# First stage: the split into parts runs half a batch behind the projections, and GpSimd makes the next tile's sine product ahead of each third part

## What was changed

In the step of half n, the engines now work on the projections of n and on the split of n - 1. TensorE turns block j of half n - 1 behind the queries and keys of tile j of half n, and the next input and the values follow. VectorE puts the subtraction of one block of half n - 1 behind each sum into `roped`, which has two buffers now. ScalarE does the whole split of n - 1 before it copies the turned input of half n + 1 out of PSUM, and within a block it waits for the subtraction before it goes to the next. GpSimd makes the sine product of tile j + 1 before the third part of block j. The sine product is one instruction of 512 elements with swapped neighbours (an inner step of -1) instead of two of 256. The stores of the parts move half a batch later, and the last half's split follows the loop.

```diff
 # TensorE
-            def turn_roped(n, k):
+            def turn_roped(n, k, u):
+                pe.wait_ge(roped_set, JT * (n + 1))
                 at_least(pe, rest_set, M * n + k - 1)
...
                 for j in range(JT):
                     queries_keys(n, u, j)
-                values(n, u)
+                    if not first(b, u):
+                        turn_roped(n - 1, j, 1 - u)
                 if not (last and u == 1):
                     turn(b + u, 1 - u)
-                pe.wait_ge(roped_set, JT * (n + 1))
-                for k in range(M):
-                    turn_roped(n, k)
+                values(n, u)
             batches(pe, body)
+            for k in range(M):
+                turn_roped(2 * B - 1, k, 1)
 # VectorE
-                at_least(dve, r_turned, M * n)
-                dve.tensor_tensor(roped[:, j, :], by_cos[j % 2][:, :], by_sin[j % 2][:, :], ALU.add).then_inc(roped_set, 1)
+                at_least(dve, r_turned, M * (n - 1))
+                dve.tensor_tensor(roped[u][:, j, :], by_cos[j % 2][:, :], by_sin[j % 2][:, :], ALU.add).then_inc(roped_set, 1)
...
                     if j + 1 < JT:
                         biased(n, u, j + 1)
-                    rotated(n, j)
+                    rotated(n, j, u)
+                    if not first(b, u):
+                        left(n - 1, j, 1 - u)
                 dve.wait_ge(v_made, n + 1)
...
-                for k in range(M):
-                    left(n, k, u)
 # ScalarE
                 n = 2 * b + u
+                if not first(b, u):
+                    split(n - 1, b + u - 1, 1 - u)
                 if not (last and u == 1):
                     turned(n + 1, 1 - u)
+
+            def split(n, b, u):
                 at_least(act, parts_out[u], 16 * M * b)
                 for k in range(M):
                     act.wait_ge(r_turned, M * n + k + 1)
                     act.activation(parts[u][:, k, 0, :], ps_t[:, k % 2, :], ACT.Copy).then_inc(first_set, 1)
-                    if k > 0:
-                        second(n, k - 1, u)
-                second(n, M - 1, u)
+                    second(n, k, u)
 # GpSimd
-                for odd, angle in enumerate((neg_sin, sin)):
-                    pool.tensor_tensor(out[:, :, :, odd], pairs[:, :, :, 1 - odd],
-                                       angle[:, u * JT + j, :].unsqueeze(1).to_broadcast([P, 2 * H, D // 2]), ALU.mult).then_inc(by_sin_set, 1)
+                pairs = qk[j % 2][:, :]
+                swapped_pairs = bass.AP(pairs.tensor, pairs.offset + 1, [list(pairs.ap[0]), [D, 2 * H], [2, D // 2], [-1, 2]])
+                pool.tensor_tensor(by_sin[j % 2][:, :].rearrange("p (h i two) -> p h i two", i=D // 2, two=2), swapped_pairs,
+                                   both_sin[:, u * JT + j, :, :].unsqueeze(1).to_broadcast([P, 2 * H, D // 2, 2]), ALU.mult).then_inc(by_sin_set, 1)
...
                 for j in range(JT):
                     swapped(n, u, j)
-                at_least(pool, parts_out[u], 16 * M * b)
-                for k in range(M):
-                    third(n, k, u)
+                    if j > 0 and not first(b, u):
+                        third(n - 1, j - 1, 1 - u)
+                if not first(b, u):
+                    third(n - 1, M - 1, 1 - u)
```

More of the change, by code:

```diff
@@ L70, in batches @@
 def batches(eng, body):
-    for u in range(2):
-        body(0, u, False)
-    with eng.Fori(1, B - 1) as b:
+    for b in range(2):
+        for u in range(2):
+            body(b, u, False)
+    with eng.Fori(2, B - 1) as b:
         for u in range(2):
@@ L116, in phase_qkv @@
         cos, sin = m.sb("cos", [P, KT, D // 2]), m.sb("sin", [P, KT, D // 2])
-        neg_sin = m.sb("neg_sin", [P, KT, D // 2])
+        both_sin = m.sb("both_sin", [P, KT, D // 2, 2])
         w = m.sb("w", [P, CC, 3 * C])
@@ L124, in phase_qkv @@
         by_sin = [m.sb(f"by_sin{i}", [P, QK]) for i in range(2)]
-        roped = m.sb("roped", [P, JT, QK])
+        roped = [m.sb(f"roped{u}", [P, JT, QK]) for u in range(2)]
         rest = [m.sb(f"rest{i}", [P, HALF]) for i in range(2)]
@@ L152, in phase_qkv, with first @@
         CONSTS = 5
+        def first(b, u):
+            return isinstance(b, int) and b == 0 and u == 0
         @block.sync
@@ L168, in body, with store_parts @@
                     sp.dma_start(xin[u][:, :, :], xs[b + 1, u]).then_inc(x_in[u], 16)
+                if not first(b, u):
+                    store_parts(n - 1, b + u - 1, 1 - u)
+                sp.wait_ge(va_set, n + 1)
+                sp.dma_start(v_aug[b, :, u * JT:(u + 1) * JT, :],
+                             va[u][:, :, :, :].rearrange("p j h d -> p j (h d)")).then_inc(v_out[u], 16)
+            def store_parts(n, b, u):
                 sp.wait_ge(third_set, M * (n + 1))
@@ L172, in body @@
                     sp.dma_start(dst, parts[u][:, c, :, :]).then_inc(parts_out[u], 16)
-                sp.wait_ge(va_set, n + 1)
-                sp.dma_start(v_aug[b, :, u * JT:(u + 1) * JT, :],
-                             va[u][:, :, :, :].rearrange("p j h d -> p j (h d)")).then_inc(v_out[u], 16)
             batches(sp, body)
+            store_parts(2 * B - 1, B - 1, 1)
             for u in range(2):
@@ L207, in values @@
                 mm.then_inc(v_made, 1)
-            def turn_roped(n, k):
+            def turn_roped(n, k, u):
+                pe.wait_ge(roped_set, JT * (n + 1))
                 at_least(pe, rest_set, M * n + k - 1)
                 for j in range(JT):
-                    mm = pe.transpose(ps_t[:, k % 2, j * P:(j + 1) * P], roped[:, j, k * P:(k + 1) * P], ident[:, :])
+                    mm = pe.transpose(ps_t[:, k % 2, j * P:(j + 1) * P], roped[u][:, j, k * P:(k + 1) * P], ident[:, :])
                 mm.then_inc(r_turned, 1)
@@ L233, in _ @@
             dve.wait_ge(const_in, 16 * CONSTS)
-            dve.tensor_scalar(neg_sin[:, :, :], sin[:, :, :], -1.0, None, ALU.mult).then_inc(sin_set, 1)
+            dve.tensor_scalar(both_sin[:, :, :, 0], sin[:, :, :], -1.0, None, ALU.mult).then_inc(sin_set, 1)
+            dve.tensor_copy(both_sin[:, :, :, 1], sin[:, :, :]).then_inc(sin_set, 1)
             dve.wait_ge(pads_set, 4)
@@ L238, in biased @@
                 dve.wait_ge(qk_made, JT * n + j + 1)
-                at_least(dve, by_sin_set, 2 * (JT * n + j - 1))
+                at_least(dve, by_sin_set, JT * n + j - 1)
                 at_least(dve, cos_set, JT * n + j - 1)
@@ L247, in biased, with rotated @@
                                   tile.unsqueeze(1).unsqueeze(3).to_broadcast([P, 2 * H, D // 2, 2]), ALU.mult).then_inc(cos_set, 1)
-            def rotated(n, j):
-                dve.wait_ge(by_sin_set, 2 * (JT * n + j + 1))
+            def rotated(n, j, u):
+                dve.wait_ge(by_sin_set, JT * n + j + 1)
                 dve.wait_ge(cos_set, JT * n + j + 1)
-                at_least(dve, r_turned, M * n)
-                dve.tensor_tensor(roped[:, j, :], by_cos[j % 2][:, :], by_sin[j % 2][:, :], ALU.add).then_inc(roped_set, 1)
+                at_least(dve, r_turned, M * (n - 1))
+                dve.tensor_tensor(roped[u][:, j, :], by_cos[j % 2][:, :], by_sin[j % 2][:, :], ALU.add).then_inc(roped_set, 1)
             def left(n, k, u):
@@ L272, in step @@
                                   ALU.add).then_inc(va_set, 1)
-                for k in range(M):
-                    left(n, k, u)
             batches(dve, step)
+            for k in range(M):
+                left(2 * B - 1, k, 1)
         @block.scalar
@@ L298, in body @@
                     act.activation(parts[u][:, k, 0, :], ps_t[:, k % 2, :], ACT.Copy).then_inc(first_set, 1)
-                    if k > 0:
-                        second(n, k - 1, u)
-                second(n, M - 1, u)
+                    second(n, k, u)
             batches(act, body)
+            split(2 * B - 1, B - 1, 1)
         @block.gpsimd
@@ L311, in _ @@
                 pool.memset(va[u][:, :, :, D:D + 1], 1.0).then_inc(pads_set, 1)
-            pool.wait_ge(sin_set, 1)
+            pool.wait_ge(sin_set, 2)
             def swapped(n, u, j):
@@ L317, in swapped @@
                 at_least(pool, roped_set, JT * n + j - 1)
-                pairs = qk[j % 2][:, :].rearrange("p (h i two) -> p h i two", i=D // 2, two=2)
-                out = by_sin[j % 2][:, :].rearrange("p (h i two) -> p h i two", i=D // 2, two=2)
-                for odd, angle in enumerate((neg_sin, sin)):
-                    pool.tensor_tensor(out[:, :, :, odd], pairs[:, :, :, 1 - odd],
-                                       angle[:, u * JT + j, :].unsqueeze(1).to_broadcast([P, 2 * H, D // 2]), ALU.mult).then_inc(by_sin_set, 1)
+                pairs = qk[j % 2][:, :]
+                swapped_pairs = bass.AP(pairs.tensor, pairs.offset + 1, [list(pairs.ap[0]), [D, 2 * H], [2, D // 2], [-1, 2]])
+                pool.tensor_tensor(by_sin[j % 2][:, :].rearrange("p (h i two) -> p h i two", i=D // 2, two=2), swapped_pairs,
```

(13 more changed lines are left out.)

## What the kernel has to compute

```python
def rope(x):                                   # x: (B, H, T, D), D = 16
    x1, x2 = pairs_of_last_axis(x)
    rot = stack((-x2, x1))                     # neighbours swapped, one negated
    return x * cos + rot * sin
qkv = x @ w_attn + b_attn                      # x: (8, 1024, 256), w: (256, 768)
q, k, v = split(qkv, 3)                        # 16 heads of 16
q, k = rope(q), rope(k)
...
```

## Baseline

| | before |
|---|---|
| median of three runs | 3234.46 us |
| profiled execution: time, span | 3247.88 us, 3246.5 us |
| PE busy, whole span | 2462.8 us (76%) |
| DVE busy | 2294.1 us (71%) |
| ACT busy | 1196.0 us (37%) |
| POOL busy | 1721.7 us (53%) |
| stretch 140 to 160 us: PE, DVE, ACT, POOL busy | 16.90, 15.07, 6.98, 14.64 us |
| stretch 160 to 180 us: PE, DVE, ACT, POOL busy | 17.70, 14.16, 7.15, 14.80 us |
| granted TensorE clock in these two stretches | 0.84 and 0.90 |

### One profiled run, no edit

One profiled execution on the slowest core, in us unless ns is written; L12 is line 12 of the kernel. 1 busy time (PEld: TensorE's weight loads), 2 busy tenths in 40 slices (PEclk: granted clock), 3 DMA queues, 4 the chain that ended last, 5 costly groups with the idle time before them and its releaser, 6 DMA issues. The chain is left out here.

```text
span 3246.5 us, 47980 instructions
## 1 busy us (share of the span) xinstructions
PE 2462.8 (76%) x13304; PEld 1390.5 (43%) x13304; DVE 2294.1 (71%) x3855; ACT 1196.0 (37%) x2079; POOL 1721.7 (53%) x2154
## 2 busy tenths in 40 slices
PE   7885899999999999588857666665358775679644
PEld 4553344444444443366634333333235553566322
DVE  6775787877877886165627999999959998224535
ACT  2322266666666667355522122222111110341103
POOL 6776233333333434233312999999924776237772
PEclk9897799999999999799979888887558887789777
DMA  4554433333333331222222000000023322884214
GB/s 142 165 174 161 101 106 104 92 100 104 103 92 105 105 100 46 71 83 91 78 94 84 13 26 26 26 26 13 13 80 103 119 69 73 286 299 136 69 45 156
DMA packets 286912, 315.09 MB, mean 97 GB/s; under 512 B 56594, under 2 KB 234375, under 8 KB 284676
## 3 DMA queue, kind: packets, MB, share of 16 engines
q1 hardware_dynamic: 265476, 278.78, 27.8%
q0 software_dynamic: 21248, 33.95, 3.4%
HBM read 213.68 MB, written 122.69 MB: 104 GB/s over the span
## 5 line engine op out<-in xcount | busy, mean ns | idle before, releaser
L729 DVE TENSOR_REDUCE att_neg<-att_ps_ring 128x1 f32<-128x512 f32 (+3 forms) x1216 | 745.6, 655 | 196.7 <-PE att_ps_ring L631 160.6
L698 ACT ACTIVATE att_probs<-att_ps_t 128x1024 f32<-128x1024 f32 (+3 forms) x768 | 582.5, 808 | 372.7 <-PE att_ps_t L648 367.9
L628 PE MATMUL att_ps_ring<-att_K,att_Q 96*128 96x512 bf16 (+3 forms) x1536 | 458.8, 341 | 29.9 <-DMA att_V<-v_aug 29.0
L648 PE MATMUL att_ps_t<-att_Q,att_K 99*128 99x512 bf16 (+3 forms) x1536 | 360.3, 330 | 23.3 <-issue 14.0
L662 PE MATMUL att_ps_o<-att_probs,att_V 128*32 128x512 f32 (+3 forms) x3072 | 332.3, 505 | 1.7 <-POOL att_probs L605 1.0
L604 POOL TENSOR_TENSOR att_beat<-att_idle 128x1 f32<-128x1 f32 x512 | 100.5, 196 | 420.0 <-ACT att_probs L698 419.3
L628 PEld LDWEIGHTS att_ps_ring<-att_K,att_Q 96*128 96x128 bf16 x1536 | 146.7, 99 | 340.2 <-DVE att_neg L729 226.1
L1340 PE MATMUL ax_ps_in<-ax_wi,ax_xT 128*128 128x512 f32 (+2 forms) x768 | 275.4, 489 | 11.5 <-ACT ax_xT L1400 11.2
L1264 POOL TENSOR_TENSOR ax_pv<-ax_v,ax_pr 128x2048 f32<-128x2048 f32 x60 | 271.9, 4532 | 1.2 <-POOL ax_pr L1286 0.3
L1471 DVE TENSOR_TENSOR ax_prod<-ax_qkd 128x2048 f32<-128x2048 f32 x64 | 226.6, 3550 | 30.9 <-ACT ax_qkd L1415 29.4
L1743 POOL DMA_INDIRECT slots_x<-rt_to_send,rt_to_slot x160 | 190.9, 1193 | 50.2 <-issue 50.2
(11 more groups left out here) (240 smaller groups left out, 4628.4 us busy)
## 6 DMA issues: line engine op xcount, KB each, us to landing
q_parts<-qkv_parts SPq DMA_DIRECT2D x64, 384.0 KB, 3.6
att_Q<-q_parts SPq DMA_DIRECT2D x192, 128.0 KB, 2.7
att_K<-q_parts SPq DMA_DIRECT2D x192, 128.0 KB, 2.7
v_aug<-qkv_va SPq DMA_DIRECT2D x16, 1024.0 KB, 6.6
att_V<-v_aug SPq DMA_DIRECT2D x32, 512.0 KB, 4.7
att_inv_wide<-inv_d SPq DMA_DIRECT2D x32, 512.0 KB
ex_wgu<-fn_expert_gate_up_w_dram SPq DMA_DIRECT2D x64, 256.0 KB, 3.9
qkv_xin<-in_L_attn_x_dram SPq DMA_DIRECT2D x16, 512.0 KB, 6.5
```

What stands on the lines that cost most here:

```text
L628: mm = pe.matmul(bank[:, at * w:(at + 1) * w], Q[s.slot][0:KROWS, j, i * P:(i + 1) * P], K[s.slot][0:KROWS, j, HALF * c:HALF * c + w], sta ...
L648: mm = pe.matmul(ps_t[:, hp, x, 0:w], K[s.slot][0:KROWS + SPLITS, j, kt * P:(kt + 1) * P], Q[s.slot][0:KROWS + SPLITS, j, q0:q0 + w], star ...
L698: act.activation(probs[:, a % BUFS, 2 * hp:2 * hp + 2, 0:w], ps_t[:, hp, :, 0:w], ACT.Exp, scale=SCALE).then_inc(exp_done, 1)
L729: dve.tensor_reduce(neg[:, c, :].rearrange("p (j i) -> p j i", i=KT)[:, heads.start:heads.stop, i], bank[:, 0:len(heads) * w].rearrange("p ...
```

## A guess before measuring

A serial chain bounds each first-stage step: 5.0 + 9.7 (VectorE) + 3 + 2.2 = 19.9, taken as 19.7 us. 14 steps add 17, the first saves 5, the last split costs 2.5: about 15 us more, 3249 us (3222 to 3280).

## Timing with the edit

The edit cost 0.91% of the run time.

The changed kernel took 3265.74 us (median of four runs, 3264.90 to 3266.88), the kernel before 3234.57 us beside it: a ratio of 1.0091, with a 95% interval of 1.0076 to 1.0105. In a second comparison, later, it was 3269.91 against 3240.20 us, 1.0096 (1.0078 to 1.0115). It is slower by about 30 us.

The account below looks back on a forecast made before the run.

Parts of the forecast that it names:

- main cause: First stage: ScalarE copies the next half's turned input only behind the whole split, which waits for VectorE's last subtraction; step 19.7 us.
- first stage: Stage of projections and split: 14 steps of 19.7 us, 17 us more in all; the stage about 15 us longer.
- port waits: First stage: VectorE and GpSimd take turns when both read SBUF alone, an estimated 3 us in a step.
- first step: First stage's start: it has no split and saves 5 us.
- the stretch behind the last half's first matmul: First stage's end: the last half's split behind the loop costs 2.5 us.
- the two tiles and the turned block: Step of the first stage: two tiles take half of 9.03 us, a turned block about 0.5, together 5.0 us.
- second part: End of a step: the last second part, the copies (1.08) and the hand-overs add 2.2 us.
- later stages do not change: Behind the first stage, attention included: no change in time.
- The way to the other side: First stage: VectorE seldom meets GpSimd, TensorE's clock stays faster; step 16.5 us, kernel about 3204 us; chance of faster 0.22.

## Looking back

### Why the prediction was right about the direction and wrong about the size

The forecast was 3249 us, 14.5 us slower; measured were 31.2 us more in one comparison and 29.7 in another.

**The main cause was foreseen, and it holds.** ScalarE runs its instructions in the order in which they stand, and the change put the copy of the next half's turned input behind the whole split of the half before. That split ends with VectorE's last subtraction, so the copy came 4.3 us after its input was there, and TensorE stood idle for 1.95 to 2.09 us at the start of 13 of 14 steps. In the first profiled execution such a step took 18.4 to 18.5 us where the granted clock stayed at 1.00, and 20.1 to 20.2 where it was 0.92 in the mean, with a part at the lower level. With the copies alone put ahead of the third block's second rounding and the fourth block's roundings, and all else as changed, that wait was gone, a step took 16.1 to 16.2 us, the first stage 291.7 instead of 338.8 to 341.6 us, and the kernel 3224.0 us, 0.9934 (0.9911 to 0.9958) of the kernel before. The Trainium skill's page "PSUM — Partial Sum Buffer", section "Engine vs sequencer instructions", calls ScalarE's queue strict FIFO; the trace agrees, with the copies at 162.70 us for an input that was complete at 158.4.

**The port waits were sized well, and by themselves they do not make the loss.** Forecast were 3 us in a step, for the turns that VectorE and GpSimd take when both read SBUF. Three of the four sums took 1.64 to 1.75 us instead of 0.69, which is 3.0 us, and the last waited 0.56 us for the sine product. With the copy early these sums took the same 91.9 us in the whole stage, and yet the kernel was faster than before. With the copy late they stand ahead of it on the same chain: with the sine product in two halves TensorE's wait grew from 2.03 to 3.51 us, and the kernel took 3299.77 us. A late copy with shorter port waits was not tried, so how the loss divides between the two is not shown. In the old order, where no split ran beside the sums, the wide sine product alone cost 1.0041 (1.0027 to 1.0054). The Trainium skill's page "SBUF — State Buffer", section "Who interferes with whom", says that a VectorE instruction with two SBUF inputs contends with a GpSimd instruction that reads SBUF, and that one with at most one such input, outside the two-port modes, doesn't; the trace agrees: the sums and not the subtractions, 0.68 us throughout, were held up.

**The first stage was sized nearly right.** Forecast were a step of 19.7 us against 18.5 before, and 15 us for the stage. From the first matmul of the second half to that of the last, 14 steps took 19.59 and 19.71 us each in the two executions of the changed kernel, against 18.28, 18.21 and 18.21 in three of the kernel before. That is 19.9 us more by the means, where 17 were forecast: a half before was read from one interval of 18.5 us, and the mean was 18.2. The first step saved 4.2 us (forecast: 5), and the stretch behind the last half's first matmul took 1.5 us more (forecast: 2.5). The stage took 338.8 and 341.6 us against 321.8 to 324.3, 17.2 us more by the means. That the mean step fell on 19.7 us is in part luck, since no step took that long: the two tiles and the turned block, put at 5.0 us, took 4.2 in a step at the full clock and 5.9 in one of the longer kind, and the forecast did not tell the two apart. Its turned block and its second part stand in none of the rows that it cites for them; the trace of the kernel before has them at about 0.55 and 0.63 us.

**The step that failed is "later stages do not change", a term put at nothing.** Attention, whose code is untouched, took 1005.8 and 1008.8 us in the two executions of the changed kernel and 1004.8, 1000.6 and 994.5 in three of the kernel before: 7.3 us more by the means, beside a spread of 10.3 us in the kernel before alone. The three other kernels with an altered first stage agree with the direction: 1009.1 us with the wide sine product alone, 1009.8 with the late copy and two sine products, 1015.8 with the copy early. All five executions lie above all three of the kernel before, and their first stages were shorter than its own in one case and longer in four, so the length of the first stage doesn't decide it. TensorE waited in attention 11.6 to 17.3 us in these five for a small transfer into `att_Q`, against 2.9 to 7.2; for the changed kernel that is 8.3 us more by the means. With the copy early, half of the 31 us that the first stage had gained over the mean before was given back in attention. That longer waits go with a longer attention is shown; why they are longer behind an altered first stage was not tried and stays open.

**What is left, about 6 us, no trace holds.** The five profiled executions of the two kernels differ by 24.2 us by their means (17.2 and 7.3 in these two stages, hardly anything elsewhere), the timed medians by 30. The execution whose rows priced the forecast took 3247.88 us, and the sum was added to a median of 3234.46 us, from executions of which there was no trace.

**The way to the other side** was a step of 16.5 us if VectorE met GpSimd seldom and the clock stayed high, with a kernel of 3204 us. The kernel with the copy early reached 16.1 to 16.2 us with the clock at 1.00 and all the meetings in place: the clock's half of the condition held, the other half was not needed, and the place of the copy was missing from it. It took 3224 us and not 3204; attention took 15.8 us longer than the mean before.

### What to carry to other kernels

When work is moved half a step back to fill idle engines, look on each in-order engine for the instruction that feeds the next step, and put it ahead of the moved work: one copy in the wrong place turned a gain of some 17 us into a loss of 30. A wait at a step's border can cost a second time, because TensorE's clock may fall behind it: in one execution nine of the 13 steps that began with a wait of 2 us took 1.7 us longer than the other four, and without the wait no step did. Whether two instructions should be one depends on what stands behind them: the wide product was a loss in the old order and a gain in the new one.

### What the runs showed that was not expected

- In the changed kernel, after about the same wait of TensorE, 2.03 and 2.09 us, the first tile's queries and keys took 1.98 us in one step and 3.53 in the next. The granted clock was 1.00 (2.4 GHz) over the first step and 0.92 over the second, where it was 0.50 (1.2 GHz) from 183 to 186 us, behind the wait. With the copy early, where that wait is absent, the clock was 1.00 from 27 to 255 us, and every tile in the steps from 125 to 180 us took 1.88 us; in the kernel before it was 0.88 to 0.89 over its middle steps.
- Making GpSimd's instruction shorter made the changed kernel longer: with the sine product in two halves the first stage took 366.2 us instead of 338.8 to 341.6. The pair takes 2.09 instead of 1.72 us and the next third part then reads SBUF ahead of VectorE's last sum.
- The time of attention, whose code no run touched, moved by up to 21 us over eight executions (994.5 to 1015.8), with TensorE's waits for one kind of small transfer moving from 2.9 to 17.3 us.
